# Graph network on one core: the last gathers by half of the target nodes, and products begun at the first turned columns

**Profiler page.** The page is one execution under the profiler, slowest core; times in us unless marked ns, Lnnn a source line. Parts: engine busy times, 40 slices in busy tenths (PEclk is TensorE's granted clock), DMA queues, the critical chain, the costliest instruction groups (busy, mean ns, idle before and its releaser), DMA issues.

```text
span 592.3 us, 8593 instructions
## 1 busy us (share of the span) xinstructions
PE 574.9 (97%) x3032; PEld 488.0 (82%) x3032; DVE 461.2 (78%) x791; ACT 369.1 (62%) x564; POOL 225.2 (38%) x211
## 2 busy tenths in 40 slices
PE   7989999999999999999999999999999999999895
PEld 6778888888888888888888888888888889677763
DVE  4986587878778887788998789879776566897667
ACT  5866686767778767777776778767275543311242
POOL 4065577556666544555444555530000000200011
PEclk9999999999999999999999999999999999999998
DMA  8255487295567636555553975323172404000000
GB/s 300 74 196 163 153 284 220 112 289 176 171 200 209 200 106 234 155 160 205 169 199 118 316 237 179 100 82 91 46 302 89 152 0 143 0 2 0 1 0 35
DMA packets 34504, 86.86 MB, mean 147 GB/s; under 512 B 3872, under 2 KB 23200, under 8 KB 29856
## 3 DMA queue, kind: packets, MB, share of 16 engines
q1 hardware_dynamic: 27264, 67.09, 36.1%
q0 software_dynamic: 6912, 19.10, 8.6%
q10 hardware_dynamic: 288, 0.13, 0.1%
HBM read 66.69 MB, written 19.62 MB: 146 GB/s over the span
## 4 chain that ended last, share of the span: by engine, by line
PE 84%; DVE 9%; ACT 2%; issue 2%; POOL 1%; DMA 1%; POOLq 0%; ACTq 0%
PE ps L1352 27%; PE ps L1404 10%; PE ps L1558 7%; PE ps L1410 5%; PE ps L1386 5%; PE ps L1447 5%; PE ps L1382 5%; PE ps L1381 4%; PE ps L1522 4%; PE ps L1599 2%; PE ps L1449 2%; PE ps L1651 1%; PE ps L1570 1%; PE ps L1589 1%; PE ps L1476 1%
## 5 line engine op out<-in xcount | busy, mean ns | idle before, releaser
L497 POOL DMA_INDIRECT sorted_rows<-m,place x120 | 167.2, 1393 | 151.4 <-ACT m L560 123.4
L543 ACT ACTIVATE m_hi<-ps,cols 128x512 fp32r<-128x512 f32 x128 | 88.7, 693 | 67.7 <-PE ps L1352 41.4
L877 DVE TENSOR_TENSOR m_lo<-m_out,m_hi 128x512 fp32r<-128x512 f32 x128 | 88.4, 692 | 51.9 <-ACT m_out L545 48.9
L1352 PE MATMUL ps<-x_hi,w_hi 128*128 128x512 f32 x248 | 97.1, 391 | 0.5 <-DVE x_lo L751 0.5
L1352 PE MATMUL ps<-x_lo,w_hi 128*128 128x512 f32 x248 | 97.0, 391 | 0.0
L1352 PE MATMUL ps<-x_hi,w_lo 128*128 128x512 f32 x248 | 96.7, 390 | 0.0
L545 ACT ACTIVATE m_out<-ps,cols 128x512 f32<-128x512 f32 x128 | 88.5, 691 | 1.8 <-DVE m_lo L877 1.8
L751 DVE TENSOR_TENSOR x_lo<-x_raw,x_hi 128x1024 fp32r<-128x1024 f32 x62 | 73.1, 1218 | 5.4 <-ACT x_hi L537 5.4
L1404 PE MATMUL ps<-w_lo,m_hi 128*128 128x256 f32 x256 | 64.2, 283 | 0.0
L1404 PE MATMUL ps<-w_hi,m_hi 128*128 128x256 f32 x256 | 64.0, 282 | 0.0
L560 ACT ACTIVATE m<-m_in 128x512 f32<-128x512 f32 x64 | 39.5, 634 | 37.9 <-DVE m_in L890 37.9
(11 more groups left out here) (229 smaller groups left out, 1136.9 us busy)
## 6 DMA issues: line engine op xcount, KB each, us to landing
x_raw<-in_edges_dram SPq DMA_DIRECT2D x31, 1024.0 KB, 6.1
sorted_raw<-sorted_rows SPq DMA_DIRECT2D x24, 647.5 KB, 4.5
sorted_raw<-sorted_rows SPq DMA_DIRECT2D x6, 518.0 KB, 4.0
d_w<-in_d_dram SPq DMA_DIRECT2D x3, 1024.0 KB, 8.8
d_w<-in_d_dram SPq DMA_DIRECT2D x1, 3072.0 KB, 9.8
rows<-in_rows_dram SPq DMA_DIRECT2D x1, 2176.0 KB, 10.1
sorted_rows<-m,place POOLq DMA_INDIRECT x120, 4.7
w_raw<-in_w_dram SPq DMA_DIRECT2D x4, 256.0 KB, 5.4
```

What stands on the lines that cost most here:

```text
L497: pool.indirect_dma_start(out=sorted_d, out_offset=bass.IndirectOffsetOnAxis(ap=place[:, at:at + 1], axis=0), in_=m2[:, b % 2, t], in_offs ...
L543: nc.scalar.activation(out_hi[:, m], ps[:, bank], ACT.Gelu, bias=col(bias, m)).then_inc(hi_signal, 1)
L877: nc.vector.tensor_tensor(lo[:, m], m_out[:, m], hi[:, m].bitcast(F32), ALU.subtract).then_inc(done, 1)
L1352: last = nc.tensor.matmul(out, left, right, start=(k == 0 and i == 0), stop=(k == KE - 1 and i == 2))
```

**Starting point.**

| what | value |
|---|---|
| time, median of 3 runs | 594.38 us (593.96 to 594.39) |
| the profiled execution | 594.87 us, its span 592.3 us |
| TensorE busy (matmul) | 574.9 us, 97% |
| VectorE busy | 461.2 us, 78% |
| ScalarE busy | 369.1 us, 62% |
| GpSimd busy | 225.2 us, 38% |
| chain that ended last, by engine | PE 84%, DVE 9%, ACT 2%, issue 2%, POOL 1%, DMA 1% |

**Task.**

```python
Q, K, V = (x @ Wq), (x @ Wk), (x @ Wv)              # each (N, 8 heads, 32)
score = softmax(einsum('nhd,ngd->nhg', Q, K) / sqrt(32))
x1 = einsum('nhg,ngd->nhd', score, V).reshape(N, 256)
attn_out = segment_sum(x1[dst] * x1[src], dst, N)
h = layernorm(x + attn_out @ O_w + O_b, ln1_w, ln1_b)
ffn = relu(h @ f1_w + f1_b) @ f2_w + f2_b
h = layernorm(h + ffn, ln2_w, ln2_b)
# then a GRU cell on h, a residual and a last layer norm
```

**Modification.**

`gather` takes a half of the targets. The first two gathers keep their order; the last two are done for the first half, then gather 2 for the second half, the transposes of the first half, and gather 3 for the second half. In `norm`, the statistics of a chunk follow its own sum directly. The waits for `act_T` move from in front of a product to each of its two pieces of 128 features.

```diff
             def norm(half, done, product, add):
 
-                sums_and_stats(NODE_HALF[half], done, product, add)
+                for c in NODE_HALF[half]:
+                    dve.wait_ge(done, c + 1)
+                    link(nc.vector.tensor_tensor(res[:, c], product(c), add[:, c], ALU.add))
+                    ins = nc.vector.bn_stats(stats[:, c], res[:, c])
+                link(ins)
                 moments(NODE_HALF[half])
...
-            def to_columns(weights, chunks, m, rhs, half, out):
+            def to_columns(weights, chunks, m, rhs, half, out, ready=0):
                 for k in range(chunks):
+                    if ready:
+                        pe.wait_ge(act_ready, ready - chunks + k + 1)
                     last = nc.tensor.matmul(...)
...
-            def to_rows(lhs, chunks, weights, half, done):
+            def to_rows(lhs, chunks, weights, half, done, ready):
                 for c in NODE_HALF[half]:
                     for k in range(chunks):
+                        if c == NODE_HALF[half][0]:
+                            pe.wait_ge(act_ready, ready - chunks + k + 1)
                         last = nc.tensor.matmul(...)
...
             def qkv(c):
-                pe.wait_ge(act_ready, turned[c // 2])
...
                     for k in range(KH):
+                        pe.wait_ge(act_ready, turned[c // 2] - KH + k + 1)
                         last = nc.tensor.matmul(...)
...
-            def gather(s):
+            def gather(s, half):
...
-                for c in range(NC):
+                for c in NODE_HALF[half]:
                     last = nc.tensor.matmul(product_rows(c), count[:, s, c * P:(c + 1) * P], x1[:, s], ...)
-                    if s == NC - 1 and c % 2:
-                        last.then_inc(gathered, 1)
+                if s == NC - 1:
+                    last.then_inc(gathered, 1)
...
-            gather(0)
-            gather(1)
+            for at in range(2):
+                for half in range(2):
+                    gather(at, half)
             add_up(2, OUT_BANK[2], prod_ready, (6,))
-            gather(2)
-            gather(3)
+            gather(2, 0)
+            gather(3, 0)
+            gather(2, 1)
+            turned = [turn_rows(hat, 0), None]
+            gather(3, 1)
             pe.wait_ge(second_loaded, SECOND)
-            for half in range(2):
-                pe.wait_ge(act_ready, turn_rows(hat, half))
-                to_rows(act_T, KH, wo, half, o_done)
+            to_rows(act_T, KH, wo, 0, o_done, turned[0])
+            turned[1] = turn_rows(hat, 1)
+            to_rows(act_T, KH, wo, 1, o_done, turned[1])
             turned = [turn_rows(hat, 0), None]
             for half in range(2):
-                pe.wait_ge(act_ready, turned[half])
...
-                        last = to_columns(f1_w, KH, m, act_T, half, ...)
+                        last = to_columns(f1_w, KH, m, act_T, half, ..., 0 if m else turned[half])
```

More of the change, by code:

```diff
@@ L1626, in _ @@
             pe.wait_ge(count_step, 1 + 4 * COUNTS)
-            gather(0)
-            gather(1)
+            for at in range(2):
+                for half in range(2):
+                    gather(at, half)
             add_up(2, OUT_BANK[2], prod_ready, (6,))
-            gather(2)
-            gather(3)
+            gather(2, 0)
[3 more added lines that the diff above has]
+            gather(3, 1)
             pe.wait_ge(second_loaded, SECOND)
-            for half in range(2):
-                pe.wait_ge(act_ready, turn_rows(hat, half))
-                to_rows(act_T, KH, wo, half, o_done)
+            to_rows(act_T, KH, wo, 0, o_done, turned[0])
+            turned[1] = turn_rows(hat, 1)
+            to_rows(act_T, KH, wo, 1, o_done, turned[1])
             turned = [turn_rows(hat, 0), None]
             for half in range(2):
-                pe.wait_ge(act_ready, turned[half])
                 for pair in range(2):
                     for m in (2 * pair, 2 * pair + 1):
-                        last = to_columns(f1_w, KH, m, act_T, half, ps[:, pair, (m % 2) * NH:(m % 2 + 1) * NH])
+                        last = to_columns(f1_w, KH, m, act_T, half, ps[:, pair, (m % 2) * NH:(m % 2 + 1) * NH],
+                                          0 if m else turned[half])
                     last.then_inc(f1_done, 1)
```

**Outcome.** Change in run time: -0.3%.

The changed kernel takes 591.97 us (median of 9 runs, 591.75 to 593.02) against 593.96 us for the kernel before on the same chip: a ratio of 0.997, 95% interval 0.9962 to 0.9979. By this ratio it is 1.8 us less, between 1.2 and 2.3 us; the two medians lie 2.0 us apart. The profiled span is 590.1 us against 592.3 us.

What follows compares the result with a forecast made beforehand. One chain through TensorE, ScalarE and VectorE bounds the kernel's end, with TensorE idle only at joints. Terms 0.75 + 0.33 (1.08) + 0.47 make 1.55 us; 594.38 - 1.55 = 592.8 us, range 592.1 to 593.7.

Steps and rivals of the forecast that it cites:

- Gathers for the first half early, the last of the rest behind the transposes: At the first output product: it starts at 545.90 and not about 546.65, after the column copy, gaining 0.75 us.
- The first output product itself: First output product: column copies are done when the last gathers end at 545.90; no gain in its own duration was claimed.
- The second output product on one copy: Second output product: begins when one of two copies is done, half of 0.67 us earlier, 0.33 us more.
- Statistics behind each sum: First norm: 0.37 of 0.74 us of statistics moves into the wait for the second sum, keeping the norm level with TensorE.
- The feed-forward product on one scaling: First feed-forward product: begins after one of two scalings; its second chunk waits for the other, so two passes, 0.47 us, are hidden.
- Carried to the end: From the feed-forward product on: 3.72 us of products open a stretch without TensorE gaps, so the 1.55 us gain lasts.
- Earlier query and key products earn nothing: Query and key products: no gain, since VectorE takes up their first result about 0.5 us after it is there.
- The other side, transposes among the gathers stalling TensorE: At the gathers: transposes and added waits stall TensorE, the second half arrives late, giving 594.8 us; chance of slower 0.03.

**Why the prediction was right, and which terms it mis-sized.**

The forecast was 592.8 us, 1.55 us less than before, within 592.1 and 593.7 us. The changed kernel took 591.97 us and the kernel before 593.96 on the same chip: a ratio of 0.997 (0.9962 to 0.9979), 1.8 us less (1.2 to 2.3), and 1.64 us less in the stretch that the change acts on, from the start of the last two gathers to the end of the first half of the feed-forward product. The direction and the main mechanism held and the sum came within 0.1 us of the trace. That it came so close is in part luck: 0.26 us that the forecast lacked stand against 0.06 us too much in two of its terms, 0.08 us lost at the transposes and 0.03 us of rounding and the feed-forward product. From the 594.38 us on which the forecast was built the ratio gives 592.6 us, inside the range; the bare 591.97 us lies just below it because the kernel before, too, ran 0.4 us lower in nine runs (593.96) than in the three of the forecast.

The main cause: TensorE, which leads the chain to the end, no longer rests while VectorE and ScalarE prepare the first half of the nodes, and the products start on the first of two pieces of their turned columns. With the new order alone the stretch from the last gathers to the end of the first feed-forward half shrank from 15.45 to 14.65 us; with the order put back but everything else kept it was 14.54 us; with the waits by piece undone alone it was 14.63 us; with all of the change it was 13.81 us. About half of the gain is the order and half is the waits by piece, and the statistics behind each sum give 0.20 us of it, only together with those waits.

- **Gathers for the first half early, the last of the rest behind the transposes: forecast 0.75 us at the first output product, measured 0.75.** The product began 4.99 us after the gathers before and 4.24 us after. The last four gather passes (0.87 us on the chain) fill the time in which ScalarE copies the turned columns.
- **The first output product itself: no term forecast, measured 0.26 us.** It took 1.99 us before and 1.73 us after. This step failed: the forecast held that the copies are done by the time the gathers make way and left it at that. Both copies are, but a product that waits for both begins its first weight load only 0.05 us ahead of that time; waiting for one, the load runs beside the gathers. With the waits put back the product took 1.94 us, so 0.21 of the 0.26 us are the waits by piece; the other 0.05 us came with the new order alone.
- **The second output product on one copy: forecast 0.33 us, measured 0.28** (0.67 us of copies on the chain became 0.39).
- **Statistics behind each sum: forecast 0.37 us off the norm, and the norm level with TensorE, so no term of the sum. Measured 0.20 us, and the norm is not level: this step failed too.** The second chunk's normalized rows end at 549.98 us (549.24 + 0.74), after the output product before the transposes (549.93), and the transposes take 0.56 us where they take 0.45 with nothing to wait for. Before the change these rows ended 0.03 us ahead of that product (551.79 against 551.82); at this joint TensorE gained 0.28 us by its copy and the norm only 0.20 by its statistics. With the statistics put back behind both sums they took 0.75 us, and the stretch grew by 0.20 us. The term was too large because a statistic that follows its own sum has to wait for it (0.46 us from start to start), which the first of a pair need not (0.34), and because it takes 0.43 us alone and not half of the pair's 0.74.
- **The feed-forward product on one scaling: forecast 0.47 us, measured 0.46** (1.03 us on the chain became 0.57).
- **Together:** 0.75 + 0.26 + 0.28 + 0.46 us, less 0.08 at the transposes (0.48 us before, 0.56 after), is 1.67 us; the stretch is 1.64 us shorter, the rest being rounding and the feed-forward product's 0.02 us.
- **Carried to the end: held.** From the end of the stretch to the last normalized rows it is 32.65 us before and 32.64 us after.
- **Earlier query and key products earn nothing: held.** From the second dense product of the first network to the last gathers it is 92.72 us before, 92.71 us after and 92.71 us with these waits put back. ScalarE copied the first result out 0.83 us ahead of VectorE's score product after the change (508.96 against 509.79) and 0.55 us ahead before: VectorE takes it up only behind its own norm.
- **The other side, transposes among the gathers stalling TensorE: it did not come.** On the chain the transposes among the gathers take 0.52 us, at most 0.07 more than where they wait for nothing, and the passes behind them follow without a gap.

The profiled spans differ by 2.2 us, and 0.60 us of that is not the change: it is there ahead of all changed code, and the start of the last gathers scattered between 540.58 and 541.70 us in six traces.

**What to carry to other kernels.**

Where an in-order engine leads the chain and rests only at joints, look for work of the other half that can stand in each joint: sending the half that is needed first ahead, and leaving the rest until the hand-over is under way, gave 0.75 us here for no work saved. Wait for pieces of an operand and not for the whole: here it hid all but the first piece (0.28 and 0.46 us), and it also freed the first weight load from the last piece (0.21 us). Parts that meet at one joint do not add up: statistics moved off the norm were worth 0.02 us until the waits by piece made the norm the last to arrive, and 0.20 us then; so try each part by undoing it in the finished kernel too.

**What the runs showed of the hardware.**

A product of eight passes took 1.99 us on the chain when TensorE had rested in front of it, 1.94 when its first weight load was held until shortly before the work ahead ended, and 1.73 when that load ran beside the work ahead. The Trainium skill, "TensorE: Matmul & The Clock Gate", section "Step-by-step: what each phase is for", says that weight loads are pulled ahead of matmuls in flight, where the row groups do not conflict or the load goes to the background weight buffer; the trace agrees that they are pulled ahead: the load at 544.97 us stands beside gathers that hold TensorE until 545.30. A load still waits for what the program makes it wait for: with both copies awaited, where it reads only the first, it began at 545.17 us for gathers that ended at 545.22, and that is what the 0.21 us are.

The same power of 1/std on GpSimd took 0.69 to 0.70 us in seven of the last eight norms of a half and 1.6 us in the one that began beside a VectorE product with two inputs, both out of `qk_rows`, before and after alike. The timeline of the kernel after:

```profile
506.34 0.69 POOL L507 TENSOR_TENSOR norm_cols<-norm_cols 128x2 f32<-128x2 f32 x1 [2.66 <-DVE norm_cols L1052]
...
509.79 1.22 DVE L1212 TENSOR_TENSOR prod<-qk_rows 128x1024 f32<-128x1024 f32 x1
...
509.96 1.59 POOL L507 TENSOR_TENSOR norm_cols<-norm_cols 128x2 f32<-128x2 f32 x1 [2.94 <-DVE norm_cols L1052]
```

It stands on the chain. The Trainium skill, "GPSIMD Engine Reference", section "Specifications", says that GpSimd contends with VectorE instructions with two inputs from SBUF; these rows agree, but no run here moved the one off the other, so the cause is not shown.
